# A four-layer graph network: the layer norm, the maxima and the score rows of an item one step earlier, sign tiles waiting by pairs, and new orders of work on every engine

## The diff under test

- A step carries six items: `z` (layer norm, moved here from `a`, one step earlier), `a` (h, transposes, projection; now also the maximum over the second scores and the score row), `b`, `m`, `f`, and `e` (the end of the convolution's second layer norm and its residual).
- The spread score row is no longer a product with a replicated weight and a copy of 128x1024. One transpose gives it as 8x128, a small copy takes it to SBUF, SyncE writes it to memory, waits, and reads it back spread over all partitions, into one of two buffers.
- A pair of sign tiles waits for the `miss` of that pair of the item before.
- In PSUM the transposes take one bank instead of two; the maxima, means and the score row get a bank of their own.
- The convolution's parts are cut directly from `hc`, which gets three buffers; ScalarE's copy of it to `top` goes.
- VectorE, ScalarE and TensorE get a new order for each kind of step. GpSimd does the residual of a convolution one step later. The load of `betas` and the stores of the output are placed between the score rows on SyncE.

The core of the diff; the lists of the other kinds of step are of the same sort.

```diff
         hp = sb("hp", [P, 2, T, G + 2])
-        s1bc = sb("s1bc", [P, N])
-        hc = sb("hc", [P, 2, T, 2 * D])
+        s1row = sb("s1row", [T, 2, P])
+        s1bc = sb("s1bc", [P, 2, N])
+        s1_rows = nc.dram_tensor("s1_rows", [2, T, P], F32).ap()
+        hc = sb("hc", [P, 3, T, 2 * D])
         ab = sb("ab", [P, T, D])
...
 
         acc = ps("acc", [P, CH, 512])
-        tp = ps("tp", [P, 2, 512])
+        tp = ps("tp", [P, 512])
+        small = ps("small", [P, 512])
+        s1t, mx = small[0:T, 0:P], small[:, P:512]
...
+        def run(step):
+
+            items = [(l, b) for l in range(LAYERS) for b in range(B)] + [None] * 3
+            for k in range(LAYERS * B):
+                step(items[k + 3], items[k + 2], items[k + 1], items[k], items[k - 1] if k else None,
+                     items[k - 2] if k > 1 else None, k % 2)
+            step(None, None, None, None, items[LAYERS * B - 1], None, 0)
...
+            def spread_s1(a):
+                n, par = att_item(*a), a[1] % 2
+                sync.wait_ge(S["s1row_done"], n)
+                sync.dma_start(s1_rows[par], s1row[:, par]).then_inc(S["s1dram_done"], 16)
+                sync.wait_ge(S["s1dram_done"], 16 * n)
+                flat = s1_rows[par].rearrange("(o t) p -> o (t p)", o=1)
+                sync.dma_start(s1bc[:, par], flat.to_broadcast([P, N])).then_inc(S["s1bc_done"], 16)
...
+            for b in range(B):
+                spread_s1((ATT0, b))
+                if b == 2:
+                    sync.dma_start(betas[:], w_in["L1_gnn_ln_beta"].rearrange("(o t d) -> o t d", o=1, t=1).to_broadcast([P, T, D]))\
+                        .then_inc(S["betas_in"], 16)
+            for b in range(B):
+                spread_s1((ATT3, b))
+                if b >= 4:
+                    store(b - 4)
...
+            def max_A(b, par):
...
-            def step(a, b, m, f, half):
+            def masks(b, par, k):
+                miss_B(b, par, k)
+                cmp_B(b, par, k)
+
+            def step(z, a, b, m, f, e, half):
                 other = 1 - half
-
                 from_chan = f and f[0] == CHAN
-                if b and b[0] in ATT:
-                    sum_A(a)
-                    max_B(b, other)
-                    cent_A(a)
+                if b and b[0] in ATT and not from_chan:
+                    h_A(a, half)
+                    diag_B(b)
                     diff_F(f, other)
-                    if not from_chan:
-                        rden_F(f, other)
-                    else:
-                        fill(f, other)
-                    var_A(a)
-                    diag_B(b)
-                    if not from_chan:
-                        att_F(f, other)
-                    miss_B(b, other, 0)
-                    cmp_B(b, other, 0)
                     shift_B(b, other)
+                    rden_F(f, other)
                     hm_B(b, f, other)
-                    h_A(a, half)
+                    att_F(f, other)
+                    masks(b, other, 0)
                     top_B(b, other)
                     rest_B(b, other)
                     low_B(b, other)
-                    miss_B(b, other, 1)
-                    cmp_B(b, other, 1)
+                    sum_A(z)
+                    cent_A(z)
+                    masks(b, other, 1)
                     elu_F(f, other)
+                    var_A(z)
                     diff_half(m, half, 0)
-                    miss_B(b, other, 2)
-                    cmp_B(b, other, 2)
-                    if from_chan:
-                        rden_F(f, other)
-                        att_F(f, other)
-                    miss_B(b, other, 3)
-                    cmp_B(b, other, 3)
-                elif b and from_chan:
-                    sum_A(a)
-                    cent_A(a)
+                    masks(b, other, 2)
+                    max_A(a, half)
+                    masks(b, other, 3)
+                elif b and b[0] in ATT:
+                    h_A(a, half)
+                    diag_B(b)
                     diff_F(f, other)
                     fill(f, other)
-                    var_A(a)
-                    rden_F(f, other)
...
...
                 w = width[b[0]]
                 if b[0] == MEAN:
-                    dve.wait_ge(S["topcopy_done"], b[1] + 1)
+                    dve.wait_ge(S["hc_done"], b[1] + 1)
                 else:
                     dve.wait_ge(S["top_done"], avg_item(*b))
-                v.tensor_tensor(rest[:, par, :, 0:w], top[:, par, :, 0:w], upper(top[:, par])[:, :, 0:w],
-                                ALU.subtract).then_inc(S["rest_done"], 1)
+                first = hc[:, b[1] % 3, :, D:2 * D] if b[0] == MEAN else top[:, par, :, 0:w]
...
+                    act.wait_ge(S["s1bc_done"], 16 * n)
                 for j in range(j0, j1):
-                    s.activation(below[:, j], s1bc[:], ACT.Sign, bias=hp[:, par, j, 1:2]).then_inc(S["below_done"], 1)
+                    if n > 1 and j % PAIR == 0:
+                        act.wait_ge(S["miss_done"], PAIRS * (n - 2) + j // PAIR + 1)
+                    s.activation(below[:, j], s1bc[:, par], ACT.Sign, bias=hp[:, par, j, 1:2]).then_inc(S["below_done"], 1)
...
+            def step(z, a, b, m, f, e, half):
                 other = 1 - half
-                if m and b and m[0] == b[0] == CHAN:
-                    sq_A(a)
-                    relu_F(f)
+                if b and b[0] in ATT:
+                    below_B(b, other, 0, 1)
+                    if f and f[0] in ATT:
+                        evac_M(f, other, 3)
+                    below_B(b, other, 1, 2)
+                    hT_A(a, half)
+                    ex_B(b, other)
+                    evac_M(m, half, 0)
+                    below_B(b, other, 2, 3)
+                    hp_A(a, half)
+                    elu_F(f)
+                    below_B(b, other, 3, 4)
+                    evac_M(m, half, 1)
+                    s1_A(a, half)
+                    below_B(b, other, 4, 5)
+                    sq_A(z)
+                    below_B(b, other, 5, 6)
+                    evac_M(m, half, 2)
+                    below_B(b, other, 6, T)
...
+                    pe.wait_ge(S["hp_done"], att_item(*a))
+                    if avg_item(*a) > 1:
+                        pe.wait_ge(S["hm_done"], avg_item(*a) - 1)
+                    if att_item(*a) > 1:
+                        pe.wait_ge(S["s1row_done"], att_item(*a) - 1)
+                    nc.tensor.transpose(s1t, hp[:, par, :, 0], ident[:]).then_inc(S["s1t_done"], 1)
...
-            def step(a, b, m, f, half):
+            def step(z, a, b, m, f, e, half):
                 other = 1 - half
-                wide = m and m[0] in ATT
-                within = wide or a and a[0] in ATT
-                main_M(m, half, 0)
-                main_M(m, half, 1)
-                mxt_B(b, other)
-                main_M(m, half, 2)
-                mbc_B(b, other)
-                main_M(m, half, 3)
-                main_M(m, half, 4)
-                if within:
+                if m and m[0] in ATT:
+                    mxt_B(b, other)
+                    main_M(m, half, 0)
                     tr_A(a, half)
-                main_M(m, half, 5)
-                if within and not wide:
+                    main_M(m, half, 1)
+                    mbc_B(b, other)
+                    main_M(m, half, 2)
                     proj_A(a, b)
-                main_M(m, half, 6)
-                if wide:
+                    main_M(m, half, 3)
+                    main_M(m, half, 4)
+                    s1_A(a, half)
+                    main_M(m, half, 5)
+                    main_M(m, half, 6)
+                    main_M(m, half, 7)
+                elif m and m[0] == CHAN:
+                    main_M(m, half, 0)
+                    tr_A(a, half)
+                    main_M(m, half, 1)
+                    mxt_B(b, other)
+                    main_M(m, half, 2)
+                    main_M(m, half, 3)
                     proj_A(a, b)
-                elif within:
-                    s1_A(a)
-                main_M(m, half, 7)
-                if wide:
-                    s1_A(a)
-                elif not within:
+                    mbc_B(b, other)
+                    main_M(m, half, 4)
+                    main_M(m, half, 5)
+                    s1_A(a, half)
+                    main_M(m, half, 6)
+                    main_M(m, half, 7)
+                else:
+                    main_M(m, half, 0)
+                    mxt_B(b, other)
+                    main_M(m, half, 1)
+                    main_M(m, half, 2)
```

More of the change, by code:

```diff
@@ L260, in _ @@
                 sync.dma_start(ov[:, b:b + 1], xs[:, b:b + 1]).then_inc(S["out_done"], 16)
+            for b in range(B):
[7 more added lines that the diff above has]
+                    store(b - 4)
+            for b in range(B - 4, B):
+                store(b)
             sync.wait_ge(S["out_done"], 16 * B)
@@ L321, in add_F @@
```

(148 more changed lines are left out.)

133 lines of the change are left out of this document (48 added, 85 removed).

## What the kernel has to compute

```python
# x (8, 1024, 64) f32, adj (1024, 1024) int32; B = 8 items
h = relu(layernorm(x)); x = x + elu(gat(h, adj, W0, a0))            # layer 0, attention
h = relu(layernorm(x)); x = x + conv(h, adj)                        # layer 1, mean over neighbours, layer norm
h = relu(layernorm(x)); x = x + channel_softmax(h, adj)             # layer 2, softmax for each channel
h = relu(layernorm(x)); x = x + relu(gat(h, adj, W3, a3))           # layer 3, attention

def gat(h, adj, W, a):
    hp = h @ W; s1 = hp @ a[:64]; s2 = hp @ a[64:]
    e = leaky_relu(s1[:, :, None] + s2[:, None, :], 0.2)
    return softmax(where(adj > 0, e, -9e15), axis=-1) @ hp

def conv(x, adj):
    A = adj > 0; agg = (A @ x) / max(deg, 1)
    out = relu(x @ W_self + b_self + where(deg > 0, agg @ W_neigh + b_neigh, 0))
    return layernorm(out) * gamma + beta

def channel_softmax(x, adj):
    feat = softplus(x * k0 + b0); scores = feat * wa + ba
    return sum_j softmax_j(where(adj[i, j] > 0, scores[j, d], -1e9)) * feat[j, d]
```

## The kernel as it stood

| what | value |
|---|---|
| time, median of 3 runs | 524.29 us (523.53 to 529.41) |
| the profiled execution's own time | 529.05 us |
| its span in the profile | 527.2 us |
| TensorE busy | 456.0 us, 86% |
| VectorE busy | 442.2 us, 84% |
| ScalarE busy | 340.8 us, 65% |
| GpSimd busy | 112.8 us, 21% |
| the chain that ended last | VectorE 35%, TensorE 33%, ScalarE 17%, issue 6% |

### Its profile

How to read it: one execution, slowest core, us unless ns; L and a number is a source line. 1 busy time by engine, 2 the same in 40 slices (tenths; PEclk the granted TensorE clock), 3 DMA queues, 4 the chain that set the end, 5 groups by cost and what they waited for, 6 DMA issues and landing times.

```text
span 527.2 us, 21839 instructions
## 1 busy us (share of the span) xinstructions
PE 456.0 (86%) x9940; PEld 427.4 (81%) x9940; DVE 442.2 (84%) x837; ACT 340.8 (65%) x739; POOL 112.8 (21%) x95
## 2 busy tenths in 40 slices
PE   1669999999989987785886998989989799999995
PEld 1458889988889886784786998989979689988895
DVE  3698999999986687887679888889699989999882
ACT  1564889888883654465555566753777578787851
POOL 2201112122122255543321111111101202222000
PEclk9967999999998998999699798999999899999999
DMA  7600010011122222341101111101101111110112
GB/s 247 249 11 2 4 22 11 16 22 24 23 44 43 44 42 43 54 71 22 21 2 21 21 23 21 22 2 22 22 1 24 23 42 42 44 25 22 43 44 62
DMA packets 10364, 20.37 MB, mean 39 GB/s; under 512 B 2720, under 2 KB 2720, under 8 KB 9760
## 3 DMA queue, kind: packets, MB, share of 16 engines
q0 software_dynamic: 5616, 10.23, 11.3%
q1 hardware_dynamic: 3600, 4.52, 2.5%
q10 hardware_dynamic: 1056, 4.23, 2.1%
HBM read 6.65 MB, written 2.10 MB: 17 GB/s over the span
## 4 chain that ended last, share of the span: by engine, by line
DVE 35%; PE 33%; ACT 17%; issue 6%; POOL 1%; ACTq 0%; DVEq 0%; POOLq 0%
PE acc L1045 9%; PE acc L1048 8%; PE acc L1053 7%; ACT below L829 6%; PE pj L983 5%; DVE hits L440 4%; DVE hits L448 4%; DVE rden L534 4%; DVE rest L485 3%; DVE low L493 3%; ACT h L795 2%; PE tp L967 1%; DVE var L362 1%; DVE cent L355 1%; DVE lnsum L347 1%
## 5 line engine op out<-in xcount | busy, mean ns | idle before, releaser
L1045 PE MATMUL acc<-top,hits 128*128 128x65 bf16 x1024 | 193.4, 195 | 14.5 <-DVE hits L448 14.5
L1045 PE MATMUL acc<-rest,hits 128*128 128x65 bf16 x1024 | 193.2, 196 | 0.0
L1048 PE MATMUL acc<-low,hits 128*128 128x65 bf16 x1024 | 193.2, 194 | 0.0
L1048 PE MATMUL acc<-rest,hits 128*128 128x65 bf16 x1024 | 193.1, 195 | 0.0
L1048 PE MATMUL acc<-top,hits 128*128 128x65 bf16 x1024 | 193.0, 194 | 0.0
L1045 PE MATMUL acc<-low,hits 128*128 128x65 bf16 x1024 | 192.9, 194 | 0.0
L1053 PE MATMUL acc<-top,maskT 128*128 128x64 bf16 (+1 forms) x1024 | 145.7, 212 | 5.3 <-DVE low L493 5.3
L1053 PE MATMUL acc<-rest,maskT 128*128 128x64 bf16 (+1 forms) x1024 | 145.4, 212 | 0.0
L1053 PE MATMUL acc<-low,maskT 128*128 128x64 bf16 (+1 forms) x1024 | 145.2, 210 | 0.0
L829 ACT ACTIVATE below<-s1bc,hp 128x1024 int8<-128x1024 f32 x128 | 142.3, 1140 | 0.3 <-DVE smx L395 0.2
L1045 PEld LDWEIGHTS acc<-top,hits 128*128 128x128 fp8e4 x1024 | 101.3, 99 | 26.7 <-DVE hits L448 16.3
(11 more groups left out here) (142 smaller groups left out, 937.4 us busy)
## 6 DMA issues: line engine op xcount, KB each, us to landing
x<-dx POOLq DMA_DIRECT2D x31, 256.0 KB, 3.3
hits<-in_adj ACTq DMA_DIRECT2D x4, 1024.0 KB, 8.7
x<-betas POOLq DMA_DIRECT2D x8, 256.0 KB, 3.3
out_x<-x SPq DMA_DIRECT2D x8, 256.0 KB, 2.6
x<-in_x SPq DMA_DIRECT2D x1, 1536.0 KB, 14.8
x<-in_x SPq DMA_DIRECT2D x2, 256.0 KB, 2.9
betas<-in_L_gnn_ln_beta SPq DMA_DIRECT2D x1, 256.0 KB, 25.4
acol<-in_L_gnn_a ACTq DMA_DIRECT2D x4, 0.2 KB, 2.5
```

The lines of the kernel that those rows point to most:

```text
L1045: mm(acc[:, c, o:o + V], C[:, par, j, rowt], cuts[s_][:, j, 0:V], start=(j == 0 and s_ == 0), stop=False)
L1048: last = mm(acc[:, c, o + V:o + VQ], miss[:, par, j, rowt], cuts[s_][:, j, V:VQ], start=False, stop=(j == T - 1 and s_ == 2))
```

## Timing with the edit

The kernel now needs 10.1% more time.

The changed kernel takes 577.58 us (median of 4, 576.77 to 580.43) against 524.06 us: ratio 1.1006, 95% interval 1.0924 to 1.1087. That is 53.5 us slower, where 516 us was forecast.

The account below looks back on a forecast made before the run. In a steady attention step it took VectorE as full (15.51 of 16.00 us), TensorE at 15.54. Attention plus 17, convolution minus 14, channel minus 8, crossings minus 6, first score rows plus 3: -8, so 516 us, range 499 to 532.

Parts of the forecast that it names:

- The steady attention step: Attention steps: shift waits 1.7 us where 0.5 was idle, plus 1.2 us a step, in 14 steps plus 17.
- at 2.00/71 us each: TensorE's row block 1 in the attention step: 48 products at this price, 1.35 us of a 3.0 us chain.
- Neither engine sets the step: Attention steps: broadcast products and full copy of the score row leave TensorE and ScalarE; nothing counted for this.
- The rival that was named, score rows late through memory: Each attention step waits 3 us for the shift, score-row transfers adding: plus 35, not 17; 534 us; slower 0.27.
- The convolution: Convolution steps: main products fill TensorE's idle before transposes and projection; minus 1.7 us in 8 steps, minus 14.
- The channel layer: Channel steps: TensorE idles 2.37 and VectorE 3.11 us in two steps; minus 1.1 in 7, minus 8.
- The crossings and the start: Crossings between layers, more lookahead: minus 6 us; first score rows, through memory behind the loads: plus 3.

Follow-up runs that it names:

- run 15: Not a run's label: the words say that over the whole run of the changed kernel (577.58 us) 15 shifts waited 51.4 us.

## Looking back

### Why the prediction was wrong

The main cause of the slowdown: VectorE's new attention list reaches the shift too early. With only the denominators, the division and the first sign pair put ahead of the shift again, the kernel fell from 577.6 to 545.3 us, 32.3 of the 53.5 us, and the steady attention step of the first layer from 20.4 to 16.2. In the profiled executions the two attention layers took 32.4 and 18.4 us more than before, the channel layer 7.2 more, and the convolution 8.2 less.

**The steady attention step: the mechanism was right, its size was not.** The prediction saw that the last sign pair ends VectorE's list, that h, the transposes, row block 1 and the broadcast of the maximum come behind it, and that only 1.3 us of VectorE's work covers them. It put this chain at 3.0 us, the wait of the shift at 1.7 and the price at 1.2 us a step. In the first layer the chain took 5.75 us, the wait was 4.6 and the price 4.4; over the whole run 15 shifts waited 51.4 us. The chain by its parts, in us from the end of the last sign pair to the start of the shift, also with throwaway products added that kept TensorE busy in the gap at the head of its list:

| part | forecast | changed kernel | with the added products |
|---|---|---|---|
| until the transposes begin | 0.68 | 1.66 | 0.66 |
| transposes | 0.6 | 0.88 | 0.49 |
| row block 1 | 1.35 | 2.43 | 1.58 |
| broadcast, until the shift begins | 0.4 | 0.78 | 0.78 |
| sum | 3.0 | 5.75 | 3.51 |

The step that failed is the pricing of TensorE's part of this chain at the full clock (row block 1 "at 2.00/71 us each"), with nothing for the rest of row block 0. TensorE's list now begins with the transpose of a maximum that comes almost last in VectorE's. So TensorE stands 3.4 us at the head of each step, and its clock goes to 0.50. Row block 0 starts late and at half speed and ends 1.66 us behind the last pair, 1.0 us later than h is ready; the transposes and most of row block 1 run at 0.50 too. With the added products the clock stayed at 1.00, the chain took 3.5 us, the wait was 2.4 and the step 18.2 us. So in the first layer half of the growth is the order and half the clock that the order's gap takes away. In the last layer, where the steps are 18.5 to 19.3 us at a clock of 0.91 and fell to 18.0 with the added products, the order has the larger part, about 2.1 us of 2.5 to 3.2. Covering the shift removes both, since a step of 16.2 us leaves only 1.4 us of that gap.

The Trainium skill states the rule, in "TensorE: Matmul & The Clock Gate", Part 1, "What's actually happening": the low clock is TensorE's default, and activity is what releases it. The trace agrees: 1.00 to 0.51 within a stand, and 0.50 for five busy microseconds behind it.

**A plausible repair that misses.** Giving TensorE the maximum 5 to 6 us sooner left 575.6 us. TensorE then stood 2.0 us until VectorE had emptied the part of PSUM that row block 0 writes over and 0.9 us for sign pairs, and its clock fell to 0.50 as before.

**"Neither engine sets the step", for the work taken off TensorE and ScalarE: right.** With the shift covered, the step is 16.2 us, no shorter than the 16.0 before, though ScalarE's busy time fell from 14.1 to 13.4 us.

**The rival that was named, score rows late through memory: wrong.** It gave 534 us, by a wait of 3 us in each attention step to which the transfers of the score rows add. The size of the wait was near (3.4 us, the mean of the 15), its cause was not: with the transfers of 14 of 16 rows left out the steady steps stayed at 20.4 us.

**The convolution: half right.** Forecast was minus 1.7 us a step; it was minus 0.6 (10.2 to 9.6). The wait before the projection went, but h still comes 1.4 us too late for the transposes, and VectorE's busy time rose from 8.2 to 8.6 us a step. **The channel layer: right** in its steady steps, minus 1.1 us, 15.4 to 14.3.

**The crossings and the start: wrong side.** Forecast was minus 6 and plus 3. The start cost nothing (34.4 against 35.2 us to the first low parts). The stretch of the channel layer got 7.2 us longer in spite of its faster steady steps. In the two steps that pass from there into the last layer the shift comes early as well; covered there too, they fell by 7.0 us. And the load of betas (256 KB, placed between two score rows), which the forecast did not price, made the third step of the first layer 25.2 us long. With the shift covered that step took 22.6 us, and with the load also issued one score row sooner 16.2 us, 541.0 us in all.

What stays open: 541.0 us is still 2.7% above the kernel before. The stretches with the crossing into the channel layer (140.2 us in that kernel against 131.8) and out of it (138.4 against 132.2) hold the most of that. No run took the former apart, and none joined the earlier load with the covered crossing out of the layer. Nor did any run put the maximum's transpose back behind TensorE's first row blocks, where it stood before, so how much that move alone costs is open.

### What to carry to other kernels

When one engine's list of a step ends with what another engine waits for, and that one's list begins with what the first waits for, the step is the work of the one plus the way through the other: lay enough independent work between the two points, and count the way at the clock that TensorE has after the gap, not at the one it has now. Removing the wait that the profile names (here 3.4 us for the maximum) need not help if the next waits in the same loop are nearly as long (here 2.9 us). Move an operation for what it covers, and not only for how soon its own result is wanted.

### What the runs showed of the hardware

TensorE, in the middle of eight products that wait for nothing between them, stood 7.15 us with no releaser that the profile shows, while a load of 256 KB in small pieces was under way: issued at 60.7, 15.7 us to landing, 1,064 of 1,203 packets from 59 to 79 us under 512 bytes. With the load issued some 20 us sooner, that gap was not there.

That instructions came late is the likely reading. The trace has the packets of 16 KB that a queue marked "instruction" moves. In the five kernels that issue this load at 58.7 to 60.7 us, two such packets that follow each other start 13.0 to 15.5 us apart while the load lands, and in all five TensorE's stand (5.6 to 8.2 us) ends 1.2 to 1.4 us after the second of them has landed. In the kernel with the earlier load they follow each other at 3.4 to 6.1 us in these same microseconds. Later in these runs such packets lie up to 19.8 us apart, and TensorE has no stand of that length there that the profile leaves without a releaser, so the interval alone proves nothing. Which engine a packet is for the profile does not say, and no run moved the packets alone, so the reading stays short of shown.

The Trainium skill, "Runtime: NRT & Kernel Launch", "Instruction fetch mechanics", says that instructions come by DMA in blocks and that the cost of crossing into the next is mostly hidden. The packets of 16 KB agree with the blocks. If the reading holds, the cost was not hidden here.
